# Attention values with the probabilities as the stationary operand of the matmul

### What is the reference?

```python
x = x + cross_attention(layernorm(x), ctx_2048, Wq, Wk, Wv)
x = x + moe(layernorm(x), gate_w, w_gate, w_up, w_down)

# cross_attention, 32 heads of 16 columns
q = x @ Wq.T
k_raw, v_raw = context @ Wk.T, context @ Wv.T    # columns of K and V interleaved
...
q, k = rmsnorm(q), rmsnorm(k)
scores = einsum('bhnd,bhmd->bhnm', q, k) * scale
attn = softmax(scores, axis=-1)
out = einsum('bhnm,bhmd->bhnd', attn, v)

# moe, 16 experts of 352, the best 6 by softmax score
for e in range(E):
    y = y + cw[:, e:e+1] * ((silu(h @ w_gate[e].T) * (h @ w_up[e].T)) @ w_down[e].T)
```

### What was edited?

The operands of the value products trade places. For each head and context tile, `probs` (up to 128 context rows x 100 tokens) is now the stationary operand, and 17 columns of `v_ext` (16 of V and the ones) move. The sums land with tokens on partitions, head beside head along the row, in four PSUM banks, one for each group of outputs; since several heads share a bank, `start` is set only for the first matmul of a bank. ScalarE's eight copies of sums and TensorE's eight turns are left out, and VectorE reads the sums where the matmuls put them. TensorE waits for the second normalisation of outputs before `keep_warm(8)`, in the place of the last turn. A memset of the padding of `v_ext`, the two `o_t` tiles and two semaphores go away as well.

The diff, without the hunks that remove constants and semaphores:

```diff
--- before.py
+++ after.py
@@ -142,8 +140,7 @@
         sb("proj_left", [P, (proj_base + proj_bytes - nc.sbuf_base + 3) // 4])
         k_t = sb("k_t", [P, PAIRS, M], F16)
         q_blk = sb("q_blk", [P, PAIRS, 2 * N], F16)
-        v_ext = sb("v_ext", [P, MTS, H * HV + QUAD - HV])
-        o_t = [sb(f"o_t{i}", [P, N]) for i in range(2)]
+        v_ext = sb("v_ext", [P, MTS, H * HV])
         o_inv = sb("o_inv", [N, H])
         kq_bank = ps("kq_bank", [P, 4, 512])
         tr_bank = [ps(f"tr_bank{i}", [P, 8 * P], F16) for i in range(2)]
@@ -154,8 +151,9 @@
         banks = ExitStack()
         _, ps = tensors(banks)
         s_bank = ps("s_bank", [P, SB, 512])
-        o_bank = ps("o_bank", [P, OB, 512])
-        acc_bank = ps("acc_bank", [P, AB, 512])
+        o_last = ps("o_last", [P, 512])
+        ps("tr_left", [P, 512])
+        o_bank = ps("o_bank", [P, 3, 512])
         banks.close()
 
         sb, ps = tensors(ctx)
@@ -261,6 +258,14 @@
             bank = v_bank[:, t, :] if t < 2 else kq_bank[:, len(ITEMS) - 1, :]
             return bank[0:MT[t][1], :]
 
+        def out_group(g):
+
+            return [g in groups for groups in OUT_GROUPS].index(True)
+
+        def o_sums(b):
+
+            return (o_bank[0:N, 1, :], o_bank[0:N, 2, :], o_bank[0:N, 0, :], o_last[0:N, :])[b]
+
         def hi_count(u):
 
             return sum((n in HI_ON_DVE) == (u in HI_ON_DVE) for n in range(u + 1))
@@ -419,12 +423,6 @@
                 wait(sc, pv_done, s - PR + 1)
                 nc.scalar.activation(probs[s % PR][0:rows, :], s_bank[0:rows, s % SB, 0:GH * N], ACT.Exp,
                                      scale=float(HD) ** -0.5).then_inc(probs_made, 1)
-
-            def copy_acc(g):
-
-                sc.wait_ge(pv_done, LAST_STEP[g] + 1)
-                wait(sc, o_done, g - 1)
-                nc.scalar.activation(o_t[g % 2][:, :], acc_bank[:, (g + 1) % AB, 0:N], ACT.Copy).then_inc(acc_copied, 1)
 
             def context_hi(i):
                 ks = slice(i * KT // 2, (i + 1) * KT // 2)
@@ -475,10 +473,6 @@
 
                     copy_v(2)
 
-                for g in range(HG - 1):
-                    if s == LAST_STEP[g] + (2 if g > 2 else 3):
-                        copy_acc(g)
-            copy_acc(HG - 1)
             split_hi(3)
 
             for i in range(2):
@@ -580,8 +574,8 @@
                 groups = OUT_GROUPS[b]
                 heads = slice(groups[0] * GH, (groups[-1] + 1) * GH)
                 cols = slice(heads.start * HD, heads.stop * HD)
-                dve.wait_ge(o_done, groups[-1] + 1)
-                acc = o_bank[0:N, b % OB, 0:len(groups) * P].rearrange("p (h v) -> p h v", v=QUAD)
+                dve.wait_ge(pv_done, LAST_STEP[groups[-1]] + 1)
+                acc = o_sums(b)[:, 0:(heads.stop - heads.start) * HV].rearrange("p (h v) -> p h v", v=HV)
                 nc.vector.reciprocal(o_inv[:, heads].unsqueeze(2), acc[:, :, HD:HV]).then_inc(o_inv_made, 1)
                 dve.wait_ge(o_inv_made, b + 1)
                 nc.vector.tensor_tensor(x1[:, cols].rearrange("p (h d) -> p h d", d=HD), acc[:, :, 0:HD],
@@ -818,29 +812,20 @@
 
             def values(s):
 
-
                 g, t = STEP[s]
                 rows = MT[t][1]
+                b = out_group(g)
+                first = OUT_GROUPS[b][0]
                 pe.wait_ge(probs_made, s + 1)
 
                 if g < 2:
                     pe.wait_ge(v_copied, max(t, g) + 1)
-                if t == 0:
-                    wait(pe, acc_copied, g - AB + 1)
                 for i in range(GH):
-                    col = (g * GH + i) * HV
-                    last = nc.tensor.matmul(acc_bank[i * QUAD:(i + 1) * QUAD, (g + 1) % AB, 0:N], v_ext[0:rows, t, col:col + QUAD],
-                                            probs[s % PR][0:rows, i * N:(i + 1) * N], start=(t == 0), stop=(t == MTS - 1))
+                    col, at = (g * GH + i) * HV, ((g - first) * GH + i) * HV
+                    last = nc.tensor.matmul(o_sums(b)[:, at:at + HV], probs[s % PR][0:rows, i * N:(i + 1) * N],
+                                            v_ext[0:rows, t, col:col + HV], start=((g, t, i) == (first, 0, 0)),
+                                            stop=(t == MTS - 1), skip_group_check=True)
                 last.then_inc(pv_done, 1)
-
-            def turn(g):
-
-                pe.wait_ge(acc_copied, g + 1)
-                b = [g in groups for groups in OUT_GROUPS].index(True)
-
-                wait(pe, o_normed, b - OB + 1)
-                n = g - OUT_GROUPS[b][0]
-                nc.tensor.transpose(o_bank[0:N, b % OB, n * P:(n + 1) * P], o_t[g % 2][:, :], id32[:, :]).then_inc(o_done, 1)
 
             def keep_warm(n):
@@ -897,10 +882,7 @@
 
                 if 11 < s + SB < STEPS:
                     scores(s + SB)
-                for g in range(HG - 1):
-                    if s == LAST_STEP[g] + 2:
-                        turn(g)
-            turn(HG - 1)
+            pe.wait_ge(o_normed, 2)
             keep_warm(8)
```

More of the change, by code:

```diff
@@ L49, in xattn_moe_program @@
     GH = 4
-    QUAD = 32
     HG = H // GH
@@ L58, in xattn_moe_program @@
     SB, PR = 3, 5
-    OB, AB = 2, 3
     OUT_GROUPS = [range(0, 4), range(4, 6), range(6, 7), range(7, HG)]
@@ L74, in xattn_moe_program @@
     HI_ON_DVE = (0, 1, 2)
-    assert D == KT * P == CHUNK and MTS == 3 and UNITS * CHUNK == 3 * E * FE and FT == KT and GH * QUAD == P and HV <= QUAD
+    assert D == KT * P == CHUNK and MTS == 3 and UNITS * CHUNK == 3 * E * FE and FT == KT and 4 * GH * HV <= CHUNK
     order = []
@@ L194, in xattn_moe_program @@
         v_copied, scores_done, probs_made, pv_done = sem("v_copied"), sem("scores_done"), sem("probs_made"), sem("pv_done")
-        acc_copied, o_done = sem("acc_copied"), sem("o_done")
         o_inv_made, o_normed, x1_made = sem("o_inv_made"), sem("o_normed"), sem("x1_made")
@@ L325, in _ @@
             nc.gpsimd.memset(v_ext[:, :, 0:H * HV].rearrange("p t (h v) -> p t h v", v=HV)[:, :, :, HD:HV], 1.0).then_inc(consts, 1)
-            nc.gpsimd.memset(v_ext[:, :, H * HV:], 0.0).then_inc(consts, 1)
             nc.gpsimd.memset(sc_ext[:, E:E + 1], -1.0).then_inc(consts, 1)
@@ L352, in _ @@
             layer_scale(rstd_hb, var_h, rstd_h)
-        CONSTS_SQ, CONSTS_Q, CONSTS_V, CONSTS_TOP = 5, 6, 8, 12
+        CONSTS_SQ, CONSTS_Q, CONSTS_V, CONSTS_TOP = 5, 6, 7, 11
         @block.scalar
```

### What did one profiled run look like?

The page is one execution under the profiler, slowest core; times in us unless marked ns, Lnnn a source line. Parts: engine busy times, 40 slices in busy tenths (PEclk is TensorE's granted clock), DMA queues, the critical chain, the costliest instruction groups (busy, mean ns, idle before and its releaser), DMA issues.

```text
span 157.7 us, 2325 instructions; the slowest of 8 cores (153.9 to 157.7 us)
## 1 busy us (share of the span) xinstructions
PE 146.3 (93%) x871; PEld 98.3 (62%) x871; DVE 124.9 (79%) x148; ACT 100.9 (64%) x119; POOL 17.3 (11%) x50
## 2 busy tenths in 40 slices
PE   6377999978999989999999999999999999999992
PEld 2113357756755537777777777777777777777782
DVE  0079627869999378999998989989898989899331
ACT  3054246859578868999494949587795949490210
POOL 1062048871000010000000000000000000000000
PEclk9999999999999999999999999999999999999999
DMA  5799999998149999778999999999999992000001
GB/s 101 165 343 298 280 337 326 345 351 316 69 127 337 297 268 328 254 254 295 285 310 314 322 351 337 345 351 341 337 349 335 339 360 108 0 0 4 0 0 52
DMA packets 7396, 39.14 MB, mean 248 GB/s; under 512 B 942, under 2 KB 1782, under 8 KB 3162
## 3 DMA queue, kind: packets, MB, share of 16 engines
q1 hardware_dynamic: 7386, 39.00, 75.8%
HBM read 38.79 MB, written 0.20 MB: 247 GB/s over the span
## 4 chain that ended last, share of the span: by engine, by line
PE 80%; POOL 6%; DMA 4%; DVE 3%; ACT 3%; issue 2%; SPq 1%; POOLq 0%; ACTq 0%
PE g_bank L934 19%; PE u_bank L934 19%; PE y_bank L955 18%; PE acc_bank L832 4%; DMA x_in_sb<-in_x 4%; PE s_bank L815 4%; PE kq_bank L749 3%; PE at_bank L945 2%; POOL nt L340 2%; PE kq_bank L760 2%; DVE xhat L623 2%; PE kq_bank L779 2%; POOL nt L342 2%; PE at_bank L849 1%; PE tr_bank L798 1%
## 5 line engine op out<-in xcount | busy, mean ns | idle before, releaser
L534 DVE TENSOR_TENSOR w_lo<-raw,w_hi 128x2048 fp32r<-128x2048 f32 x33 | 74.5, 2283 | 0.1
L367 ACT ACTIVATE w_hi<-raw 128x2048 fp32r<-128x2048 f32 x30 | 55.4, 1915 | 0.0
L504 ACT ACTIVATE a_hi<-at_bank 128x400 fp32r<-128x400 f32 x11 | 5.5, 505 | 24.7 <-PE at_bank L945 24.7
L955 PE MATMUL y_bank<-w_hi,a_hi 128*100 128x512 f32 x40 | 15.8, 395 | 0.0
L955 PE MATMUL y_bank<-w_hi,a_lo 128*100 128x512 f32 x40 | 15.7, 394 | 0.0
L955 PE MATMUL y_bank<-w_lo,a_hi 128*100 128x512 f32 x40 | 15.7, 393 | 0.0
L934 PE MATMUL u_bank<-w_hi,h_hi 128*100 128x512 f32 x44 | 14.3, 406 | 0.0
L934 PE MATMUL g_bank<-w_hi,h_hi 128*100 128x512 f32 x44 | 13.8, 394 | 0.3 <-ACT h_hi L487 0.3
L420 ACT ACTIVATE probs<-s_bank 128x400 f32<-128x400 f32 (+1 forms) x24 | 11.7, 504 | 3.3 <-PE s_bank L815 1.5
L934 PE MATMUL u_bank<-w_lo,h_hi 128*100 128x512 f32 x44 | 13.7, 393 | 0.0
L934 PE MATMUL g_bank<-w_hi,h_lo 128*100 128x512 f32 x44 | 13.7, 392 | 0.0
(11 more groups left out here) (142 smaller groups left out, 218.3 us busy)
## 6 DMA issues: line engine op xcount, KB each, us to landing
raw<-in_w_moe SPq DMA_DIRECT2D x33, 1024.0 KB, 10.8
w_k<-in_w_kqv SPq DMA_DIRECT2D x4, 256.0 KB, 6.9
w_q<-in_w_kqv SPq DMA_DIRECT2D x4, 256.0 KB, 6.9
w_v<-in_w_kqv SPq DMA_DIRECT2D x2, 512.0 KB, 9.4
c_t<-in_ctx_t SPq DMA_DIRECT2D x4, 180.5 KB, 6.7
x_in_sb<-in_x SPq DMA_DIRECT2D x1, 200.0 KB
out<-x SPq DMA_DIRECT2D x2, 100.0 KB
id<-in_eye SPq DMA_DIRECT2D x1, 64.0 KB, 6.3
```

The source lines that it names most:

```text
L367: nc.scalar.activation(part(u, 0)[:, :, :], raw[raw_index(u)][:, :, :], ACT.Copy).then_inc(hi_made, 1)
L504: nc.scalar.activation(a_parts[j % 2][0][:, :, :].rearrange("p k t -> p (k t)"), at_bank[:, j % 2, 0:FT * N], ACT.Copy).then_inc(a_hi_made, 1)
L534: nc.vector.tensor_tensor(part(u, 1)[:, :, :], raw[raw_index(u)][:, :, :], part(u, 0)[:, :, :].bitcast(F32), ALU.subtract).then_inc(lo_mad ...
L955: last = nc.tensor.matmul(y_bank[0:N, :], a_parts[j % 2][a][:, f, :], part(u, b)[:, f, :], start=(j == 0 and f == 0 and n == 0), stop=(j = ...
```

### How long did it take before?

| what | before |
|---|---|
| span of the profiled execution, slowest core | 157.7 us (cores: 153.9 to 157.7) |
| TensorE matmul (PE) busy | 146.3 us, 93% of the span |
| TensorE weight load (PEld) busy | 98.3 us, 62% |
| VectorE (DVE) busy | 124.9 us, 79% |
| ScalarE (ACT) busy | 100.9 us, 64% |
| one exponential of ScalarE (`probs<-s_bank`, line 420), mean | 504 ns, x24 |
| chain that ended last, share of TensorE | 80% |
| chain, share of the value products (line 832) | 4% |
| chain, share of the scores (line 815) | 4% |
| TensorE clock granted in every slice of the span | 0.9 of full speed or more |

### What happened to the run time?

The kernel now needs 11.8% more time.

The changed kernel takes 178.05 us, the median of its runs, where the kernel before took 159.45 us beside it: a ratio of 1.118 (95% interval 1.108 to 1.128), so 18.6 us slower. One slow run of each kernel (192.1 us, in which two cores of one die ran far behind the rest, and 172.72 us of the kernel before) is left out of the ratio.

A forecast was written before the change was run, and what follows sets the result against it. TensorE was taken to pace the attention stage: value products 8.5 us more, 1.4 us of turns and copy gone, net +7.1 us, less half a microsecond for hidden loads, giving 165.6 us, 8 times in 10 between 162.9 and 169.0 us.

The forecast's parts named there:

- the last term: TensorE's clock: matmuls that move so little could lower it and add more time; no size given, only a range reaching further up.
- the wide loads: Value products: loading 100 stationary columns sets the time, 0.63 us a step; 24 steps 15.1 us, 8.5 us more.
- the prediction's way to 157.6 us: Value products: 100-column loads hide behind neighbouring products, a step stays at 0.31 us, only 1.4 us is felt; no separate chance.
- The net price of the changed form at full clock: Attention stage: 8.5 us more for values, 1.4 us gone, net +7.1 us, less half a microsecond for hidden loads.
- The count of products: Value products: the change keeps 192 float32 products, two records each, so eight records a step.
- What the change takes away: Attention chain: seven turns of at least 0.11 us, last turn 0.32 us, copy 0.26 us; together 1.4 us gone.
- Loads hidden under the scores: Attention stage: first loads of a step hide under the scores, taking half a microsecond off.
- The experts' stage: Behind the attention stage: bound by TensorE, it moves by the same amount.

### Why the prediction missed the size

The forecast was 165.6 us with 169.0 us as the upper end, and the kernel took 178.05 us. The direction and the mechanism that it priced were right; the step that failed is the last term: a lower clock "could add more" had no size in the sum, and the range left 3.4 us for it (169.0 less 165.6). It cost about 11 us.

**The main cause of the outcome: the granted clock of TensorE halved in the attention stage.** In the profiled changed kernel it was 1.00 at 40 to 44 us and 0.50 from 48 to 76 us, with the engine shown as busy for 4.00 us of every 4.00, and a step of value products went from 0.64 to 1.19 us. With the same loads but 100 columns moving in place of 17, the clock stayed at 1.00 and the kernel took 166.5 us, 7.7 us above the kernel before in place of 18.6; with nothing left out and 92 small matmuls of zeros added between the products it took 168.6 us. So of the 18.6 us at least 9.5 us, and by the first of these two kernels about 11 us, are the clock's. It took both sides of the new product: with 100 columns moving, or with only 32 columns to load (a single execution), the clock stayed at 1.00. The Trainium skill (TensorE: Matmul & The Clock Gate, "What's actually happening") says that a clock gate passes only a part of the pulses to the array, set by how busy the array has been recently. The trace agrees with two levels, 1.00 and 0.50, but matmul records without a gap between them did not hold the upper one.

**Second, the wide loads: right in mechanism, and near in size.** The prediction read from the gate logits, which also have 100 stationary float32 columns and little moving (0.63 us for eight records, of which the profile shows two for each float32 product), that a step of values would cost 0.63 us in place of 0.24 to 0.31 us. At full clock it took 0.64 to 0.67 us. With 32 stationary columns in place of 100 it took 0.36 us, so the width sets it. The loads did not hide behind their neighbours, which was the prediction's way to 157.6 us. The net price of the changed form at full clock was forecast as 6.6 us; the kernel with 100 columns moving, which ran at full clock, was 7.7 us above the kernel before. That the two are so near is in part luck: on the chain the value products grew by 10.2 us where 8.5 were forecast (some 0.8 us of it, an estimate, because more columns moved), and the scores shrank by 1.8 us where 0.5 were. By the Trainium skill (TensorE: Matmul & The Clock Gate, "LDWEIGHTS (loading the stationary operand)") a load takes its number of columns divided by 1.2, in ns; by that I estimate 83 ns for 100 columns and 27 ns for 32. The traces agree at full clock with 84 ns a record (1.34 us for sixteen) and, where four heads of 32 columns lie side by side, 30 ns (0.48 us for sixteen), but the kernel with 32 stationary and 17 moving columns needed 45 ns; at the lower clock a record of 100 took 149 ns.

**The count of products was wrong, and harmless.** The prediction spoke of 192 value products of two records each; there are 24 x 4 = 96 products and 192 records. The eight records of a step, on which the sum rests, are right.

**What the change takes away was small, as forecast.** ScalarE's copies of the sums and TensorE's turns were priced at 1.4 us. The kernel before with them left out alone was 0.9 us faster (0.4 to 1.6 us); part of the gain became a wait for an exponential, 0.5 us in one place of its chain.

**Loads hidden under the scores** were put at half a microsecond. The scores' piece of the chain went from 0.28 or 0.31 us to 0.17 us a step with 100 columns moving at full clock. This term was larger than forecast, 1.8 us over the stage. The changed kernel had it too up to the fall of the clock (0.20 us); at half clock its scores took 0.33 to 0.39 us, which hid the gain.

**The experts' stage** was said to move by the same amount. It did: its `u_bank` products began 18.6 us later and the span grew by 18.6 us.

**What stays open.** What in the changed stream of products lowers the clock was not isolated. With as many zero columns added in one piece behind each step as were added in four pieces in the kernel of 168.6 us, six or seven of the eight cores stayed at 163 to 169 us and the others fell to half clock early, so the kernel took 182.2 us; these two kernels ran on different chips. And with 17 columns moving but only 32 stationary the clock held too (159.7 us, a single execution).

### What carries over to other kernels?

Before two operands change places, price the product by what becomes stationary: with float32 a stationary operand of 100 columns cost 80 to 84 ns a record here with 17 columns moving and 88 ns with 100, and four stationary operands of 32 columns side by side cost 30 to 39 ns with 100 moving. Then give the clock a price of its own: in a stretch of wide loads with little moving between them a TensorE that the profile shows as busy dropped to half clock, so read the granted clock by stage and by core, not as a mean. A path that looks like overhead (the copies and turns, 0.9 us) may be what buys a cheap form of the large work.

### What did the runs show of the hardware that was not expected?

- A TensorE with no gap between its matmuls lost half its clock and, on the slowest core, did not get it back for about 30 us (47 to 78 us). The eight warming matmuls of 512 columns took 3.41 us in place of 1.73 us there, and the clock rose only under products of the experts; on two other cores it rose during the last warming matmuls (between 73 and 74 us).
- Adding work made the kernel faster: 92 matmuls of 128 zero columns took it from 178.05 to 168.55 us.
- The cores can part: with a filling matmul behind each step the same instructions took 163.3 us on one core and 180.1 us on another of the same execution.
- The total moved did not settle it: 512 zero columns in one piece per step left one or two cores at half clock, four pieces of 128 none (on another chip).
